# A graph layer on one Trainium2 core: the support product with nodes on partitions

## The chip, the cores and the metric

The kernel runs on one core of one Trainium2 chip, in one launch. The metric is the device time in microseconds (us); lower is better. The kernel before takes 469.74 us (median of 3 runs, 469.69 to 469.95). All arithmetic is float32, or float32 split into two rounded parts (F32R) that are multiplied in three passes.

## The reference

There are 16 graphs of 512 nodes with 128 features. A first layer maps the features by a function of their norm, averages them over the neighbours (`adj`), and maps them back; a second layer is a residual convolution, an attention-like message product and a gated unit. Each ends in a layer norm. Cut to what matters here:

```python
def _L0_gnn_ref(x, adj):
    x_tangent = logmap0(x)                                  # x * artanh(|x|) / |x|, row by row
    support_t = jnp.einsum('bij,bjd->bid', adj, x_tangent)  # the support product
    return project(expmap0(support_t))                      # support * min(tanh(n), 0.996) / n, n its row norm

x = _layernorm(x + _L0_gnn_ref(x, adj), axis=-1)
x = _layernorm(x + _L1_gnn_ref(x, adj, ...), axis=-1)

# inside _L1_gnn_ref
h = relu(bn(conv1d(xc, conv1_w)));  h = bn(conv1d(h, conv2_w, pad=8))      # 17 taps
x_conv = relu(h + xc)
s = x @ w_se.T + b_se
A = exp(-dist(s)) * adj
x_nmp = A @ relu(x @ w_msg.T + b_msg)
r, z = sigmoid(...), sigmoid(...);  nn_ = tanh(gi_n + r * gh_n)
return (1.0 - z) * nn_ + z * x
```

## The kernel before

The kernel makes 16 steps, one for each graph b (Python index b, 0 to 15; steps 1 to 14 run in a hardware loop on TensorE). Each engine has its own list of instructions, written out by hand; semaphores join them. In step b the engines do three things at once: the *main* part of graph b (convolution, distances, messages, gates), the *front* of graph n = b + 1 (the first layer), and the *tail* of graph t = b - 1 (the end of the gated unit, the last layer norm).

PSUM has eight banks of 128 x 512 float32. The ones that matter here are `bank_p` (in turn: the support product of the next graph, one third of the convolution, one gate of the gated unit), `bank_x` (in turn: the first convolution, the support in rows, the transposed first-layer result) and `bank_c` (the other two thirds of the convolution).

The front of a graph, before the change:

- GpSimd makes `xt`, the scaled rows (512 nodes as 4 tiles of 128 partitions).
- TensorE (`front_support`, L988) multiplies with `xt` stationary and `adj` moving, 4 matmuls of 128x512, so that the support lies in `bank_p` transposed: features on partitions.
- ScalarE (`front_support`, L433) copies it to `supp` in SBUF.
- TensorE (`front_rows`, L995) turns it back with 4 transposes into `bank_x`: nodes on partitions.
- ScalarE (`front_squares`, L439) squares it and sums each row; GpSimd takes the root (L347), VectorE the factor (L726, L731, L734; ScalarE's tanh L444 between them).
- VectorE (`front_y1`, L740) multiplies the rows in `bank_x` by the factor and adds x: `y1`. The layer norm, `x1_rows` and four transposes (`front_x1t`, L1001) follow.

The order on TensorE in a step: first convolution, distance features and messages (L978 to L980, which start the step), the support product, two passes of the convolution into `bank_c`, two distance tiles (L1028), the four transposes of `front_rows`, the third pass, the transposes of the tail (L1008), more passes of the convolution, two distance tiles, and then `conv_part(b, 0, ...)`, the 24 matmuls of the convolution that go to `bank_p`; after that the message product (L978 to L980, `bank_y`) and the gates. VectorE's list runs from `main_h` over `main_dab`, `tail_o`, `main_msglo`, `main_am`, `tail_y2` and `main_amlo` to `front_norm`, `front_factor` and `front_y1`.

Of the kernel before, what the change touches and what calls it, by code (L numbers as in the profile page):

```python
# [10 lines left out]
ACT = mybir.ActivationFunctionType  # L11
AX = mybir.AxisListType

B, N, D = 16, 512, 128
T = N // 128
# [20 lines left out]
WARM_UP = (6, 10, 2)  # L36
# [44 lines left out]
def build(nc, x, adj_t, w_conv2, w_gru, w_small, vectors, b_msg, rows_const, ident_in, out):  # L81
# [9 lines left out]
    with ExitStack() as ctx:  # L91
        def sem(name):
            return ctx.enter_context(nc.semaphore(name))

        def sb(name, shape, dt=F32, where=ctx):
            return where.enter_context(nc.sbuf_tensor(name, shape, dt))

        def psum(name):
            return ctx.enter_context(nc.psum_tensor(name, [128, 512], F32))
# [4 lines left out]
        bank_p = psum("bank_p")  # L104
        bank_x = psum("bank_x")
# [5 lines left out]
        adj_sb = [sb(f"adj_sb{i}", [128, T, N]) for i in range(2)]  # L111
# [6 lines left out]
        ident = sb("ident", [128, 128])  # L118
# [5 lines left out]
        art = sb("art", [128, (B + 1) * T])  # L124
        x_rows = [sb(f"x_rows{i}", [128, T, 128]) for i in range(2)]
        xt = sb("xt", [128, T, 128])
        supp = sb("supp", [128, N])
        supp_sq = sb("supp_sq", [128, T, 128])
        ss = sb("ss", [128, T])
        norm0 = sb("norm0", [128, T])  # L130
# [3 lines left out]
        fac = sb("fac", [128, T])  # L134
        y1 = sb("y1", [128, T, 128])
# [70 lines left out]
            sum_sq_done small_step root_done ln_done ln_ready art_done pool_const pad_done zeros_done  # L206
            vec_eps vec_pow vec_done filt_done conv_hi_done gru_hi_done small_lo_done conv_lo_done gru_lo_done
            xt_done pow_ns pow_v1 pow_v2 xd_done
            conv1_done se_done msg_mm ghn_mm conv2_done dist_mm supp_mm srow_mm out_mm nmp_mm
            r_mm z_mm n_mm x1t_mm  # L210
            tr_done tz_done h_done smix_done small_hi_done nn_done msg_hi_done ghn_done tatb_done exp_done
            supp_out ss_done th_done xc_hi_done nm_hi_done x1t_out
            un_done npre_done hhi_done hlo_done hsum_done shi_done slo_done q_done qhi_done da_done dadb_done
            msgv_done msglo_done gate_done o_done am_done amhi_done amlo_done norm_done rnorm_done fac_done
            y1_done st1_done mv1_done ve1_done x1_done cz_done cv_done xc_lo_done
# [1 line left out]
        S = {n: sem(n) for n in names}  # L217

        def at(b, per, k):

            return b * per + k
# [179 lines left out]
        def _(act):  # L401
# [26 lines left out]

                act.activation(table_in[:], pow_half[:, 0:1], ACT.Tanh)

            def front_support(n):
                act.wait_ge(S["supp_mm"], n + 1)
                act.activation(supp[:], bank_p[:], ACT.Copy).then_inc(S["supp_out"], 1)  # L433

            def front_squares(n):

                act.wait_ge(S["srow_mm"], n + 1)
                for t in range(T):
                    act.activation(supp_sq[:, t, :], bank_x[:, t * 128:(t + 1) * 128], ACT.Square,  # L439
                                   accum_out=ss[:, t:t + 1]).then_inc(S["ss_done"], 1)  # L440

            def front_tanh(n):
# [95 lines left out]
            def step(b, par, front=True, stored=None):  # L538

                n, t = b + 1, b - 1  # L540
                early = isinstance(b, int) and b < len(AHEAD_SUMS)
                with_logs = isinstance(b, int) and b == len(AHEAD_SUMS)
                if not (isinstance(b, int) and b < 1):
                    tail_r(t)
                    tail_z(t)
                main_h(b)
                main_mix(b)
                if not (isinstance(b, int) and b < 1):
                    tail_n(t)
                if early:  # L550
                    squares_ahead(b, 0)
                main_tab(b)
                main_msg(b)
                if front:
                    front_support(n)
                if not (isinstance(b, int) and b < 2):
                    tail_out(b - 2, par, stored)
                if early:
                    squares_ahead(b, 1)
                main_exp(b, 0)  # L560
                main_exp(b, 1)
                if front:
                    front_squares(n)
                main_amhi(b, 0)
                main_amhi(b, 1)
                main_exp(b, 2)
                main_exp(b, 3)
                if front:
                    front_tanh(n)
                if early:  # L570
                    squares_ahead(b, 2)
                main_amhi(b, 2)
                main_amhi(b, 3)
                if early:
                    squares_ahead(b, 3)
                if with_logs:
                    logs(2)
                    tanh_table()
                if front:
                    front_x1(n, 1 - par)  # L580
                main_conv_hi(b)
                main_nm_hi(b)
                if front:
                    front_x1t(n, 1 - par)
                main_ghn(b)
                if early:
                    squares_ahead(b, 4)
# [9 lines left out]
                sum_squares(x_early[i], x_early[i], 2 + i, range(T))  # L597
            act.wait_ge(S["prep_small"], 16)
            act.activation(small_hi[:], small_st[:], ACT.Copy).then_inc(S["small_hi_done"], 1)
            front_support(0)  # L600
            front_squares(0)
            filter_high(0)
            front_tanh(0)
# [31 lines left out]
        def _(dve):  # L635
# [100 lines left out]
            def front_y1(n, par):  # L736

                dve.wait_ge(S["fac_done"], n + 1)
                for t in range(T):
                    dve.scalar_tensor_tensor(y1[:, t, :], bank_x[:, t * 128:(t + 1) * 128], fac[:, t:t + 1],  # L740
                                             x_rows[par][:, t, :], ALU.mult, ALU.add).then_inc(S["y1_done"], 1)

            def stats(y, st, mv, ve, b, y_sem, y_per, st_sem, mv_sem, ve_sem, part=WHOLE):
# [231 lines left out]
        def _(pe):  # L975
# [6 lines left out]
            def front_support(n, par, loaded):  # L982


                pe.wait_ge(S[f"adj_in{par}"], loaded)
                pe.wait_ge(S["xt_done"], n + 1)
                for t in range(T):
                    last = pe.matmul(bank_p[:], xt[:, t, :], adj_sb[par][:, t, :], start=t == 0, stop=t == T - 1)  # L988
                last.then_inc(S["supp_mm"], 1)

            def front_rows(n):

                pe.wait_ge(S["supp_out"], n + 1)
                for t in range(T):
                    last = pe.transpose(bank_x[:, t * 128:(t + 1) * 128], supp[:, t * 128:(t + 1) * 128], ident[:])  # L995
                last.then_inc(S["srow_mm"], 1)

            def front_x1t(n, par):
                for t in range(T):
# [35 lines left out]
            def step(b, par, first=False, front=True, loaded=None):  # L1035

                n, t = b + 1, b - 1
# [9 lines left out]
                for k in range(T):  # L1047
                    tile = slice(k * 128, (k + 1) * 128)
# [19 lines left out]
                    pe.wait_ge(S["tz_done"], b)  # L1068
                dist(b, 1)
                if front:  # L1070
                    pe.wait_ge(S["hhi_done"], b + 1)
                    front_rows(n)
                    conv_part(b, 1, 2)
                if not first:
                    pe.wait_ge(S["msgv_done"], b + 1)
# [5 lines left out]
                    dist(b, k)  # L1081
                conv_part(b, 2, 1)
                conv_part(b, 2, 2)
                if not front:
                    pe.wait_ge(S["npre_done"], b)
                pe.wait_ge(S["slo_done"], b + 1)
                conv_part(b, 0, 0)
# [5 lines left out]
                for k in range(T):  # L1093
                    pe.wait_ge(S["amlo_done"], at(b, T, k + 1))
                    ins = passes(bank_y[:], msg_hi[:, k, :], msg_lo[:, k, :], am_hi[:, k, :], am_lo[:, k, :],
                                 start=k == 0, stop=k == T - 1)
# [22 lines left out]
            def keep_clock(count):  # L1119

                for _ in range(count):
                    pe.matmul(bank_v[:], zeros[:, 0:128], zeros[:], start=True, stop=True)

            pe.wait_ge(S["zeros_done"], 1)
            keep_clock(WARM_UP[0])
            front_support(0, 0, 16)
            pe.wait_ge(S["prep_ident"], 16)
            front_rows(0)  # L1130
            keep_clock(WARM_UP[1])
            front_x1t(0, 0)
            keep_clock(WARM_UP[2])
            pe.wait_ge(S["small_lo_done"], 1)
# [46 lines left out]
```

## Time and profile before

| what | before |
|---|---|
| time, median of 3 runs | 469.74 us |
| span of the profiled execution, first to last instruction | 468.1 us |
| around the span (median less span; the profiled execution has no time of its own) | 1.6 us |
| TensorE matmul busy | 449.7 us (96%), 2580 instructions |
| TensorE weight loads busy | 369.0 us (79%) |
| VectorE busy | 370.6 us (79%) |
| ScalarE busy | 342.5 us (73%) |
| GpSimd busy | 142.6 us (30%) |
| mean granted TensorE clock | 0.991 of full |

PE is TensorE's matmul, PEld its weight load, DVE is VectorE, ACT ScalarE, POOL GpSimd. A float32 matmul that is no transpose shows as two records (two passes, each with its own weight load), a transpose or an F32R matmul as one. A record of a matmul runs from its start to the end of its results, and the next one starts before that, so the rate of a stream is read from the distance of the starts, not from the length of a record. The records of one kind that follow one another are merged into one row, with their count. Such a row's time ends with the last record.

### The profile page before, as it was taken

How to read it: one execution, taken by the hardware profiler on the slowest of the kernel's cores; microseconds unless marked ns; L12 is line 12 of the kernel's file. 1: busy time of each engine (PE TensorE's matmuls, PEld its weight loads, DVE VectorE, ACT ScalarE, POOL GpSimd, SP SyncE). 2: the span in 40 equal slices, each digit the busy share in tenths (PEclk: the TensorE clock that was granted, in tenths of full speed). 3: DMA queues.
4: the chain of work that ended last, by engine and by line, in shares of the span. 5: the costliest groups of instructions: out<-in, count | busy, mean ns of one | idle time of the engine just before them, and what ended most of it. 6: DMA issues, size and time to landing. Idle time of an engine off the chain costs nothing.

```text
span 468.1 us, 8025 instructions
## 1 busy us (share of the span) xinstructions
PE 449.7 (96%) x2580; PEld 369.0 (79%) x2580; DVE 370.6 (79%) x1000; ACT 342.5 (73%) x821; POOL 142.6 (30%) x140
## 2 busy tenths in 40 slices
PE   7889999999999999999999999999999999999891
PEld 3349888697988879797888879798887979788880
DVE  5787588997969778696978879696977869697766
ACT  6699997788678595857859585766959585785834
POOL 2331364423223141422333142322314242232301
PEclk9999999999999999999999999999999999999996
DMA  8740702130211202030121203012121203000001
GB/s 250 244 147 1 225 1 92 27 108 0 63 74 45 90 28 107 0 118 17 45 90 45 90 0 134 0 55 79 45 90 28 107 0 108 27 22 0 25 0 45
DMA packets 29406, 31.24 MB, mean 67 GB/s; under 512 B 1232, under 2 KB 19408, under 8 KB 29264
## 3 DMA queue, kind: packets, MB, share of 16 engines
q1 hardware_dynamic: 29392, 31.08, 20.4%
q8 instruction: 5, 0.08, 0.1%
q14 instruction: 9, 0.07, 0.0%
HBM read 26.88 MB, written 4.19 MB: 66 GB/s over the span
## 4 chain that ended last, share of the span: by engine, by line
PE 86%; DVE 6%; ACT 3%; DMA 2%; issue 1%; SPq 1%; ACTq 0%; POOL 0%; DVEq 0%; POOLq 0%
PE bank_c L1022 21%; PE bank_p L988 10%; PE bank_p L1022 10%; PE bank_a L979 5%; PE bank_a L978 5%; PE bank_a L980 5%; PE bank_y L978 4%; PE bank_y L980 4%; PE bank_y L979 4%; PE bank_a L1028 3%; DMA w_st<-in_w_conv 2%; PE bank_x L1001 1%; PE bank_p L978 1%; PE bank_p L979 1%; PE bank_p L980 1%; PE bank_w L1008 1%
## 5 line engine op out<-in xcount | busy, mean ns | idle before, releaser
L988 PE MATMUL bank_p<-adj_sb,xt 128*128 128x512 f32 x128 | 58.4, 599 | 1.2 <-POOL xt L330 1.1
L519 ACT ACTIVATE am_hi<-e 128x512 fp32r<-128x512 f32 x64 | 39.0, 647 | 22.6 <-DVE e L850 22.6
L363 POOL TENSOR_TENSOR rstd<-ve,neg_half_pow 128x4 f32<-128x4 f32 (+1 forms) x17 | 16.5, 972 | 116.5 <-DVE ve L759 116.5
L452 ACT ACTIVATE x_rows<-y,nbias,rstd 128x128 f32<-128x128 f32 x64 | 26.4, 484 | 34.6 <-DVE nbias L764 34.6
L352 POOL TENSOR_TENSOR rstd<-ve,neg_half_pow 128x4 f32<-128x4 f32 x16 | 21.6, 1347 | 85.5 <-DVE ve L759 85.5
L1022 PE MATMUL bank_c<-h_hi,conv_hi 128*128 128x256 f32 x288 | 46.7, 306 | 0.3 <-DVE h_lo L814 0.3
L1022 PEld LDWEIGHTS bank_c<-h_hi,conv_hi 128*128 128x128 f32 x288 | 37.4, 189 | 7.6 <-issue 7.2
L850 DVE TENSOR_TENSOR e<-e,adj_sb 128x512 f32<-128x512 f32 x64 | 42.4, 685 | 1.1 <-ACT e L515 1.1
L988 PEld LDWEIGHTS bank_p<-adj_sb,xt 128*128 128x128 f32 x128 | 23.1, 190 | 25.1 <-issue 25.1
L515 ACT ACTIVATE e<-bank_a 128x512 f32<-128x512 f32 x64 | 34.8, 596 | 10.1 <-PE bank_a L1028 10.1
L854 DVE TENSOR_TENSOR am_lo<-e,am_hi 128x512 fp32r<-128x512 f32 x64 | 41.1, 684 | 1.0 <-ACT am_hi L519 0.9
L1022 PE MATMUL bank_c<-h_lo,conv_hi 128*128 128x256 f32 x288 | 41.1, 287 | 0.0
L1022 PE MATMUL bank_c<-h_hi,conv_lo 128*128 128x256 f32 x288 | 39.4, 281 | 0.0
L1022 PEld LDWEIGHTS bank_c<-h_hi,conv_lo 128*128 128x128 f32 x288 | 37.6, 189 | 1.4
L1022 PEld LDWEIGHTS bank_c<-h_lo,conv_hi 128*128 128x128 f32 x288 | 36.7, 189 | 0.0
L347 POOL TENSOR_TENSOR norm<-ss,pow_half 128x4 f32<-128x4 f32 x16 | 16.5, 1031 | 56.9 <-ACT supp_sq L439 56.9
L357 POOL TENSOR_TENSOR xd<-x1t,nn 128x512 f32<-128x512 f32 x15 | 19.1, 1276 | 42.4 <-ACT nn L475 42.4
L535 ACT ACTIVATE y_out<-y,nbias,rstd 128x128 f32<-128x128 f32 x64 | 26.4, 484 | 3.7 <-DVE nbias L809 3.7
L747 DVE BATCH_NORM_STATS2 st<-y 128x6 f32<-128x128 f32 x128 | 27.8, 279 | 0.1
L814 DVE TENSOR_TENSOR h_lo<-h,h_hi 128x530 fp32r<-128x530 f32 x16 | 11.7, 730 | 19.1 <-ACT h_hi L482 19.1
L465 ACT ACTIVATE tr<-bank_a,der 128x512 f32<-128x512 f32 (+1 forms) x17 | 11.2, 664 | 19.8 <-PE bank_a L980 19.8
L978 PE MATMUL bank_y<-am_hi,msg_hi 128*128 128x512 f32 x64 | 25.3, 395 | 0.0
(193 smaller groups left out, 1307.1 us busy)
## 6 DMA issues: line engine op xcount, KB each, us to landing
adj_sb<-in_adj_t SPq DMA_DIRECT2D x16, 1024.0 KB, 5.3
x_rows<-in_x SPq DMA_DIRECT2D x16, 256.0 KB, 2.9
out<-y_out SPq DMA_DIRECT2D x15, 256.0 KB, 2.4
w_st<-in_w_conv SPq DMA_DIRECT2D x1, 1088.0 KB, 8.8
gru_st<-in_w_gru SPq DMA_DIRECT2D x1, 576.0 KB, 7.9
x_early<-in_x SPq DMA_DIRECT2D x2, 256.0 KB, 7.1
bmsg<-in_b_msg SPq DMA_DIRECT2D x1, 256.0 KB, 13.6
out<-y_out SPq DMA_DIRECT2D x2, 128.0 KB, 1.8
```

The lines of the kernel that those rows point to most:

```text
L452: act.activation(x1_rows[par][:, t, :], y1[:, t, :], ACT.Identity, bias=nbias1[:, t:t + 1], scale=rstd1[:, t:t + 1]).then_inc(S["x1_done"], 1)
L515: act.activation(e[:, t, :], bank_a[t % 2][:], ACT.Exp, scale=2.0).then_inc(S["exp_done"], 1)
L519: act.activation(am_hi[:, t, :], e[:, t, :], ACT.Copy).then_inc(S["amhi_done"], 1)
L535: act.activation(y_out[par][:, k, :], y2[:, k, :], ACT.Identity, bias=nbias2[:, k:k + 1], scale=rstd2[:, k:k + 1]).then_inc(S["out_done"], 1)
L747: dve.bn_stats(st[:, t, :], y[:, t, :]).then_inc(S[st_sem], 1)
L850: dve.tensor_tensor(e[:, t, :], e[:, t, :], adj_sb[par][:, t, :], ALU.mult).then_inc(S["am_done"], 1)
L854: dve.tensor_tensor(am_lo[:, t, :], e[:, t, :], am_hi[:, t, :].bitcast(F32), ALU.subtract).then_inc(S["amlo_done"], 1)
L978: pe.matmul(out_ap, w_hi, v_hi, start=start, stop=False)
L979: pe.matmul(out_ap, w_lo, v_hi, start=False, stop=False)
L980: return pe.matmul(out_ap, w_hi, v_lo, start=False, stop=stop)
L988: last = pe.matmul(bank_p[:], xt[:, t, :], adj_sb[par][:, t, :], start=t == 0, stop=t == T - 1)
L1022: last = pe.matmul(out_ap, w[:, p, s, :], v[:, signal, s:s + columns], start=which == 0 and s == 0, stop=which == 2 and s == taps - 1)
```

## The change

The support product is made with a tile of `adj` stationary and `xt` moving, in 16 matmuls of 128x128 instead of 4 of 128x512. It then lies in `bank_p` with nodes on partitions, where ScalarE squares it and VectorE reads it for `y1`. The buffer `supp`, ScalarE's copy and TensorE's `front_rows` are gone. As `bank_p` holds the support until `y1` is made, TensorE waits for all of `y1` before the convolution goes to `bank_p`. In the stretch before step 0, the ten matmuls on zeros follow the support product directly.

```diff
-            def front_support(n):
+            def front_squares(n):
+
                 act.wait_ge(S["supp_mm"], n + 1)
-                act.activation(supp[:], bank_p[:], ACT.Copy).then_inc(S["supp_out"], 1)
-
-            def front_squares(n):
-
-                act.wait_ge(S["srow_mm"], n + 1)
                 for t in range(T):
-                    act.activation(supp_sq[:, t, :], bank_x[:, t * 128:(t + 1) * 128], ACT.Square,
+                    act.activation(supp_sq[:, t, :], bank_p[:, t * 128:(t + 1) * 128], ACT.Square,
                                    accum_out=ss[:, t:t + 1]).then_inc(S["ss_done"], 1)
...
                 main_msg(b)
-                if front:
-                    front_support(n)
...
                 for t in range(T):
-                    dve.scalar_tensor_tensor(y1[:, t, :], bank_x[:, t * 128:(t + 1) * 128], fac[:, t:t + 1],
+                    dve.scalar_tensor_tensor(y1[:, t, :], bank_p[:, t * 128:(t + 1) * 128], fac[:, t:t + 1],
                                              x_rows[par][:, t, :], ALU.mult, ALU.add).then_inc(S["y1_done"], 1)
...
                 for t in range(T):
-                    last = pe.matmul(bank_p[:], xt[:, t, :], adj_sb[par][:, t, :], start=t == 0, stop=t == T - 1)
+                    tile = slice(t * 128, (t + 1) * 128)
+                    for j in range(T):
+                        last = pe.matmul(bank_p[:, tile], adj_sb[par][:, j, tile], xt[:, j, :], start=j == 0,
+                                         stop=j == T - 1)
                 last.then_inc(S["supp_mm"], 1)
-
-            def front_rows(n):
-
-                pe.wait_ge(S["supp_out"], n + 1)
-                for t in range(T):
-                    last = pe.transpose(bank_x[:, t * 128:(t + 1) * 128], supp[:, t * 128:(t + 1) * 128], ident[:])
-                last.then_inc(S["srow_mm"], 1)
...
                 dist(b, 1)
                 if front:
-                    pe.wait_ge(S["hhi_done"], b + 1)
-                    front_rows(n)
                     conv_part(b, 1, 2)
...
-                if not front:
+                if front:
+                    pe.wait_ge(S["y1_done"], at(n, T, T))
+                else:
                     pe.wait_ge(S["npre_done"], b)
                 pe.wait_ge(S["slo_done"], b + 1)
                 conv_part(b, 0, 0)
...
             front_support(0, 0, 16)
+            keep_clock(WARM_UP[1])
             pe.wait_ge(S["prep_ident"], 16)
-            front_rows(0)
-            keep_clock(WARM_UP[1])
             front_x1t(0, 0)
```

TensorE's list in a step of the loop, before, from the support product to the convolution into `bank_p`:

```order
L988 MATMUL bank_p<-adj_sb,xt 128x512 [waits xt_done]
L988 MATMUL bank_p<-adj_sb,xt 128x512 x3
...
L1028 MATMUL bank_a<-db,da 128x512 [waits tr_done,dadb_done]
L1028 MATMUL bank_a<-db,da 128x512 [waits tz_done]
L995 MATMUL bank_x<-ident,supp 128x128 [waits supp_out,hhi_done]
L995 MATMUL bank_x<-ident,supp 128x128 x3
L1022 MATMUL bank_c<-h_lo,conv_hi 128x256 x9
L1008 MATMUL bank_w<-ident,o 128x128 [waits o_done,msgv_done]
...
L1022 MATMUL bank_p<-h_hi,conv_hi 128x258 [waits slo_done]
```

The same stretch of TensorE's list after the change (line numbers are those of the changed kernel):

```order
L982 MATMUL bank_p<-xt,adj_sb 128x128 [waits xt_done]
L982 MATMUL bank_p<-xt,adj_sb 128x128 x15
...
L1016 MATMUL bank_a<-db,da 128x512 [waits tr_done,dadb_done]
L1016 MATMUL bank_a<-db,da 128x512 [waits tz_done]
L1010 MATMUL bank_c<-h_lo,conv_hi 128x256 x9
L996 MATMUL bank_w<-ident,o 128x128 [waits o_done,msgv_done]
...
L1071 ISA
L1010 MATMUL bank_p<-h_hi,conv_hi 128x258 [waits slo_done,y1_done]
```

The transposes are gone from between the distances and the third pass, 4 matmuls have become 16 of a quarter of the columns, and the first convolution matmul into `bank_p` has a second wait, on `y1_done`.

TensorE's list ahead of step 0, before:

```order
L1124 MATMUL bank_v<-zeros 128x512 x6
L988 MATMUL bank_p<-adj_sb,xt 128x512 x4
L995 MATMUL bank_x<-ident,supp 128x128 x4
L1124 MATMUL bank_v<-zeros 128x512 x10
L1001 MATMUL bank_x<-ident,x_rows 128x128 x4
L1124 MATMUL bank_v<-zeros 128x512 x2
```

And after:

```order
L1112 MATMUL bank_v<-zeros 128x512 x6
L982 MATMUL bank_p<-xt,adj_sb 128x128 x16
L1112 MATMUL bank_v<-zeros 128x512 x10
L989 MATMUL bank_x<-ident,x_rows 128x128 x4
L1112 MATMUL bank_v<-zeros 128x512 x2
```

The ten matmuls on zeros no longer stand behind the transposes of the support and their wait for ScalarE's copy and for the identity matrix.

## Rows read from the trace of the kernel before

**Rows 1.** Busy time in one step (stretch: us, engine busy and instructions, clock).

```profile
200.98:227.77 26.79, 26.79 (x161) 22.60 (x160) 21.63 (x57) 19.28 (x44) 8.20 (x8) 1.00 0.17 59
```

**Rows 2.** Timeline of TensorE in step 7: start, us, engine, line, operation, count.

```profile
217.86 0.40 PE L978 MATMUL bank_x<-x1t_hi,small_hi 128*128 128x512 f32 x1
...
220.43 0.28 PE L980 MATMUL bank_w<-small_lo,x1t_hi 128*128 128x128 f32 x1
220.54 3.65 PE L988 MATMUL bank_p<-adj_sb,xt 128*128 128x512 f32 x8
...
226.17 0.62 PE L1028 MATMUL bank_a<-db,da 128*128 128x512 f32 x2
226.63 0.60 PE L995 MATMUL bank_x<-ident,supp 128*128 128x128 f32 x4
...
232.26 1.12 PE L1022 MATMUL bank_p<-h_hi,conv_hi 128*128 128x258 f32 x8
```

**Rows 3.** The chain that ended last, same step: start, us, what.

```profile
220.71 3.49 PE bank_p L988 x8
...
226.80 0.44 PE bank_x L995 x4
```

**Rows 4.** Timeline of VectorE in the same step.

```profile
223.77 0.83 DVE L827 SCALAR_TENSOR_TENSOR da<-q_hi,rows,ta 128x512 fp32r<-128x512 f32 x1 [0.92 <-ACT tb L509]
...
229.43 1.28 DVE L854 TENSOR_TENSOR am_lo<-e,am_hi 128x512 fp32r<-128x512 f32 x2
...
231.73 1.13 DVE L740 SCALAR_TENSOR_TENSOR y<-bank_x,fac,x_rows 128x128 f32<-128x128 f32 x4
```

**Rows 5.** Timeline of ScalarE and GpSimd in the same step.

```profile
224.23 0.60 ACT L433 ACTIVATE supp<-bank_p 128x512 f32<-128x512 f32 x1
...
226.60 1.09 ACT L515 ACTIVATE e<-bank_a 128x512 f32<-128x512 f32 x2 [0.24 <-PE bank_a L1028]
...
228.57 1.19 ACT L519 ACTIVATE am_hi<-e 128x512 fp32r<-128x512 f32 x2
228.80 1.02 POOL L347 TENSOR_TENSOR norm<-ss,pow_half 128x4 f32<-128x4 f32 x1 [3.56 <-ACT supp_sq L439]
```

**Rows 6.** Step 2: VectorE's `db`, and TensorE's distances that wait for it.

```profile
91.32 0.74 DVE L829 SCALAR_TENSOR_TENSOR db<-q_hi,rows,tb 128x512 fp32r<-128x512 f32 x1
...
92.12 0.73 PE L1028 MATMUL bank_a<-db,da 128*128 128x512 f32 x2 [0.85 <-DVE db L829]
```

**Rows 7.** `y1` and the convolution into `bank_p`, step 0 (timeline).

```profile
43.00 1.13 DVE L740 SCALAR_TENSOR_TENSOR y<-bank_x,fac,x_rows 128x128 f32<-128x128 f32 x4
...
43.28 1.12 PE L1022 MATMUL bank_p<-h_hi,conv_hi 128*128 128x258 f32 x8
```

**Rows 8.** The same, step 2: `y1` (ns min/median/max, first and last start), convolution.

```profile
L740 DVE SCALAR_TENSOR_TENSOR y<-bank_x,fac,x_rows x4: 342/342/352, 98.0 to 98.8; 128x128 f32<-128x128 f32 x4
...
98.32 1.12 PE L1022 MATMUL bank_p<-h_hi,conv_hi 128*128 128x258 f32 x8
```

**Rows 9.** Timeline of TensorE ahead of step 0.

```profile
9.89 3.67 PE L988 MATMUL bank_p<-adj_sb,xt 128*128 128x512 f32 x8 [1.09 <-POOL xt L330]
...
15.95 8.75 PE L1124 MATMUL bank_v<-zeros 128*128 128x512 f32 x20
25.67 1.49 PE L1001 MATMUL bank_x<-ident,x_rows 128*128 128x128 f32 x4 [0.97 <-ACT x_rows L452]
26.99 1.88 PE L1124 MATMUL bank_v<-zeros 128*128 128x512 f32 x4
29.21 0.47 PE L978 MATMUL bank_x<-x1t_hi,small_hi 128*128 128x512 f32 x1 [0.34 <-DVE x1t_lo L769]
```

**Rows 10.** Busy times near the end; the last columns are clock, DMA share, GB/s.

```profile
457.00:459.20 2.20, 0.14 (x1) 0.14 (x2) 1.89 (x6) 2.08 (x6) 0.00 (x0) 1.00 0.00 0
459.40:461.50 2.10, 0.83 (x3) 0.29 (x2) 1.94 (x8) 0.88 (x3) 0.00 (x0) 0.50 0.12 36
```

**Rows 11.** VectorE ahead of step 0: `norm`, timeline.

```profile
19.47 0.17 DVE L726 TENSOR_SCALAR norm<-norm 128x4 f32<-128x4 f32 x1
```

More of the change, by code:

```diff
@@ L126, in build @@
         xt = sb("xt", [128, T, 128])
-        supp = sb("supp", [128, N])
         supp_sq = sb("supp_sq", [128, T, 128])
@@ L208, in build @@
             xt_done pow_ns pow_v1 pow_v2 xd_done
-            conv1_done se_done msg_mm ghn_mm conv2_done dist_mm supp_mm srow_mm out_mm nmp_mm
+            conv1_done se_done msg_mm ghn_mm conv2_done dist_mm supp_mm out_mm nmp_mm
             r_mm z_mm n_mm x1t_mm
             tr_done tz_done h_done smix_done small_hi_done nn_done msg_hi_done ghn_done tatb_done exp_done
-            supp_out ss_done th_done xc_hi_done nm_hi_done x1t_out
+            ss_done th_done xc_hi_done nm_hi_done x1t_out
             un_done npre_done hhi_done hlo_done hsum_done shi_done slo_done q_done qhi_done da_done dadb_done
@@ L599, in _ @@
             act.activation(small_hi[:], small_st[:], ACT.Copy).then_inc(S["small_hi_done"], 1)
-            front_support(0)
             front_squares(0)
```

## The prediction

> **What bounds the kernel now.** I read the busy times by stage first. A steady step takes 26.79 us, and TensorE is busy for 26.79 of them, at full clock; VectorE is busy 21.63 and ScalarE 19.28 [rows 1]. So TensorE's list is the time, as long as nothing it waits for comes late. The timeline of TensorE then gives the places in a step [rows 2]: it begins at 217.86 with the first convolution, the support product starts at 220.54, the first distances at 226.17, the four transposes at 226.63, and the convolution into `bank_p` at 232.26, that is 14.40 us into the step. None of these rows carries an idle time. The third view is the timeline of VectorE in the same step [rows 4]: from `da` at 223.77, which waited for ScalarE, to the end of `y1` at 231.73 + 1.13 = 232.86 it has no idle time in any row. Nothing on TensorE cares about that end before; the reader is to see that it lies 0.60 us after the place where the changed kernel will ask for it.
>
> **The change part by part.** There are 15 fronts: one before step 0 and one in each of steps 0 to 14, of which the last is for graph 15; so 15 steps carry the change and the front of graph 0 lies ahead of them.
>
> *The transposes.* Four of them take 0.44 us on TensorE's chain [rows 3], or 0.11 each. They go: -0.44 a step.
>
> *The product.* Before, 8 passes take 3.49 us [rows 3], 0.436 each for 512 columns. After, there are 16 matmuls in two passes, 32 passes of 128 columns, each with a fresh stationary tile. The multiplied columns are the same (32 x 128 = 8 x 512), the weight loads are four times as many. The trace has no float32 product of this shape. Near it are two streams of 128 columns with fresh weights: the float32 transposes at 0.11, and the F32R message products, whose starts lie 0.11 apart (220.43 to 220.54) [rows 2, 3]. The transposes have the same type, but one pass. From below: a quarter of a present pass, 0.109, gives 32 x 0.109 = 3.49, no change. From above: a weight load that is not hidden behind the pass before it. What such a load costs is seen where TensorE restarts after a wait: the first two distances take 0.73 where they take 0.62 in a running stream, so 0.11 more [rows 2, 6]. That is 32 x 0.22 = 7.0 us, +3.5. I take 0.115, nearer to the streams that overlap: 3.68, or +0.2 a step. Without any wait TensorE would so win 0.44 - 0.2 = 0.24 a step.
>
> The Trainium skill bears on this term. Its page "TensorE: Matmul & The Clock Gate", section "Back-to-back issue gap", gives about 81 ns for each matmul in a stream of weight load and matmul pairs of 128 columns. The streams here run at 110 ns, so the trace does not agree. By the page the product would take 32 x 0.081 = 2.6 us, but the sum would lose only the small term of am_hi below and come to 483.3, since the wait decides.
>
> *ScalarE's copy.* It takes 0.60 us at 224.23, and ScalarE is idle for 0.24 us before the first exponential at 226.60, which waits for the distances [rows 5]. Those come from TensorE's place in its list, so the copy's going only makes that idle time longer: 0. The squares, though their data is ready earlier, stay behind the exponentials in ScalarE's list.
>
> *The new wait.* `bank_p` is free only when all four parts of `y1` are made. TensorE would reach the convolution at 232.26 - 0.44 + 0.2 = 232.0, and `y1` ends at 232.86 [rows 2, 4]. Behind the wait stand the 24 matmuls into `bank_p`, the message product and all the gates, then the next step: everything. What is before `y1` on VectorE hangs on the start of the step (first convolution, h, the distance features, `da`), so it doesn't get earlier when TensorE's middle gets shorter. What TensorE wins ahead of the wait is lost in it. Against the start at 232.26 the convolution is therefore late by 0.60 us, and by the price of the restart: in step 2 `db` ends at 91.32 + 0.74 = 92.06, the distances start at 92.12 and take 0.11 us more than in a stream, together 0.17 [rows 6]. So 0.77 a step. Step 0 has `y1` at 43.00 + 1.13 = 44.13 against 43.28, 0.85 [rows 7]; step 2 has 98.8 + 0.35 = 99.15 against 98.32, 0.83 [rows 8]; the other 13 I take like step 7. Sum: 13 x 0.60 + 0.85 + 0.83 = 9.5, and 15 x 0.17 = 2.6, together 12.1. The bounds of the restart are 0.06 and 0.35 (twice what step 2 shows): 0.9 to 5.3 instead of 2.6.
>
> *am_hi.* The distances come 0.2 us later (the longer product is ahead of them, the transposes were not). The exponentials, the squares and `am_hi` follow in ScalarE's list without a gap, and `am_hi`'s first half ends near 228.57 + 0.60 = 229.17, where VectorE's `am_lo` starts at 229.43 [rows 4, 5]. 0.26 of slack takes up the 0.2; with a product that is 0.4 longer, `y1` is late by 0.15. I take 0.05 a step, 0.8 in all, bounds 0 and 3. GpSimd's root ends at 228.80 + 1.02 = 229.82, before `am_lo` is through (230.71), and has 0.8 to spare.
>
> *After the wait* nothing comes later than TensorE needs it: VectorE's and ScalarE's work for the message product and the gates hangs on `y1` and on the convolution, and had room before. No term.
>
> *Ahead of step 0.* The front of graph 0 loses a copy and four transposes, but VectorE works on filters and norms until `norm` at 19.47 [rows 11], and the squares are long done then: 0. The ten matmuls on zeros however, 8.75 us from 15.95, now start where the product ends, 9.89 + 3.67 = 13.56 [rows 9]. So they end near 22.3 instead of 24.7, and TensorE has nothing for 3.4 us, until the first transpose at 25.67; then four transposes, and real load only from 26.99. Near the end of the trace the stretch 457.0 to 459.2 has 0.14 us of work at clock 1.00, and from 459.4 the clock is 0.50, 1.2 GHz instead of 2.4 [rows 10]. So at most 2.4 us with next to no work had passed when it fell there, and I expect the clock to fall before 27 here. Then the four passes on zeros at 26.99, 1.88 us now, take 1.7 more; 0.34 of idle time behind them takes some of it, 1.4 is left. The first six matmuls of a step take 1.4 us (from 217.86 to 220.43, less 11 of 0.11 for the messages [rows 2]) and would take as much again. Bounds 0 and 2.8; I take 1.5, since the clock should come back on the way.
>
> On this the Trainium skill has a rule, same page, Part 4: transposes do not count as activity for the clock. No row here tests it. By it the four transposes at 25.67 wouldn't help, the term would go to its upper bound, and the sum to 485.3.
>
> *The sum.* 12.1 + 0.8 + 1.5 = 14.4. The profiled execution's span is 468.1, so 482.5; 1.6 us lie around it up to the median of 469.74. Predicted: 484.1 us.
>
> **The rivals.**
>
> *A. The wait is hidden, and it gets faster.* For it: ScalarE has 0.6 us less in front of the exponentials, and the squares no longer need two crossings between the engines. If `y1` came 0.9 us earlier, the step would lose 0.24, 15 x 0.24 = 3.6 us: 466. Against it: VectorE has no idle time between `da` and `y1`, and no work of its own is removed, so nothing there can move up [rows 4]. 6 in 100. It decides from the point where `y1` ends before 232.0.
>
> *B. The weight loads are not hidden.* Each pass costs up to 0.22, the product +3.5 a step. Distances, exponentials, squares and `y1` all move with it, as they follow the product, less 0.26 of slack: 15 x (0.77 + 3.2) = 60 us and the clock's 1.5: 531; with half the price 505. For it: 32 loads of float32 tiles in a row, two passes for each, have no example here. Against it: transposes and messages run at 0.11 with such loads [rows 2, 3]. 7 in 100.
>
> *C. Nothing that can be measured.* Only if `y1` came 0.8 us earlier in most steps, so that win and restart cancel: 469.7. 3 in 100.
>
> That the change does not do what it says I leave out; the order shows the 16 matmuls and the wait.
>
> **How the numbers follow.** The forecast has 84 in 100, A 6, B 7, C 3. A change within 0.2% (0.9 us) can't be told from none. Faster 0.06, same 0.03, slower 0.91. Range of the forecast: from below, restart 0.9, no am_hi, no clock: 469.7 + 10.4 = 480; I go to 478 for a VectorE that is a little quicker when TensorE stands still. From above, 9.5 + 5.3 + 3 + 2.8 = 20.6: 490.3. So 478 to 491, which leaves A, B and C outside.
>
> **What would show it.** In the profile after: a steady step of 27.5 to 27.8 us instead of 26.79; an idle time of 0.8 to 1.1 us in front of the convolution into `bank_p`, ended by VectorE's `y1`, in 15 steps; 32 passes of the product in 3.5 to 3.9 us; VectorE without idle time from `da` to `y1`; ahead of step 0 a clock of 0.50 somewhere between 24 and 31 and a step 0 that starts 0 to 2 us later. It is wrong if `y1` ends earlier than 15.0 us into the step, if the passes start more than 0.13 us apart, or if the idle time is shorter elsewhere by what it is here.

## The result and the profile after

The changed kernel takes 482.06 us (median of 4 runs, 481.46 to 482.43); the kernel before, beside it on the same chip, 469.85 us. The ratio is 1.026, 95% interval 1.0245 to 1.0274: slower by 12.2 us. Forecast were 484.1 us, with 478 to 491 as the range. The span of the profiled execution is 480.2 us, against 468.1.

The page of the changed kernel: busy times, the chain that ended last by engine and its first lines, and the convolution into `bank_p` among the costliest groups (the last number is the idle time ahead of it and what ended it):

```profile
PE 450.3 (94%) x2900; PEld 397.4 (83%) x2900; DVE 370.5 (77%) x1000; ACT 332.8 (69%) x805; POOL 142.7 (30%) x140
...
PE 44%; DVE 32%; ACT 13%; issue 8%; DMA 2%; SPq 1%; ACTq 0%; DVEq 0%; POOL 0%; POOLq 0%
PE bank_p L1010 10%; DVE e L842 5%; PE bank_a L971 4%; PE bank_a L972 4%; PE bank_a L970 4%; DVE db L821 4%; PE bank_y L972 3%; PE bank_y L970 3%; PE bank_y L971 3%; DVE am_lo L846 3%; DVE y L732 3%; ACT tb L504 2%; ACT h L477 2%; DVE h_lo L806 2%; ACT h_hi L477 2%
...
L982 PE MATMUL bank_p<-xt,adj_sb 128*128 128x128 f32 x512 | 60.6, 277 | 1.3 <-POOL xt L329 1.2
...
L1010 PE MATMUL bank_p<-h_hi,conv_hi 128*128 128x258 f32 x128 | 19.5, 295 | 12.0 <-DVE y L732 12.0
```

TensorE's busy time has hardly changed (449.7 before), its share has fallen, and 12.0 us of idle time have come ahead of one group, ended by `y1`. The same line of the page before shows that the chain was TensorE's by 86%:

```profile
PE 86%; DVE 6%; ACT 3%; DMA 2%; issue 1%; SPq 1%; ACTq 0%; POOL 0%; DVEq 0%; POOLq 0%
```

Now it passes over to ScalarE and VectorE in each step, from `h` over `da`, `db`, the adj products and `am_lo` to `y1`. ScalarE has lost the 9.7 us of the copies, and nobody was waiting for them.

TensorE in step 7 of the changed kernel, to be read beside [rows 2] (start, us, engine, line, operation, count; in brackets the idle time ahead):

```profile
224.09 0.40 PE L970 MATMUL bank_x<-x1t_hi,small_hi 128*128 128x512 f32 x1
...
226.77 3.79 PE L982 MATMUL bank_p<-xt,adj_sb 128*128 128x128 f32 x32
230.31 1.31 PE L1010 MATMUL bank_c<-h_hi,conv_hi 128*128 128x256 f32 x9
...
232.54 0.63 PE L1016 MATMUL bank_a<-db,da 128*128 128x512 f32 x2
233.01 1.25 PE L1010 MATMUL bank_c<-h_lo,conv_hi 128*128 128x256 f32 x9
...
237.13 1.24 PE L1010 MATMUL bank_c<-h_lo,conv_hi 128*128 128x256 f32 x9
239.11 1.24 PE L1010 MATMUL bank_p<-h_hi,conv_hi 128*128 128x258 f32 x8 [0.74 <-DVE y L732]
...
251.64 0.40 PE L970 MATMUL bank_x<-x1t_hi,small_hi 128*128 128x512 f32 x1
```

VectorE and ScalarE in the same step, to be read beside [rows 4, 5]:

```profile
230.00 0.83 DVE L819 SCALAR_TENSOR_TENSOR da<-q_hi,rows,ta 128x512 fp32r<-128x512 f32 x1 [0.91 <-ACT tb L504]
...
235.65 1.28 DVE L846 TENSOR_TENSOR am_lo<-e,am_hi 128x512 fp32r<-128x512 f32 x2
...
237.93 1.13 DVE L732 SCALAR_TENSOR_TENSOR y<-bank_p,fac,x_rows 128x128 f32<-128x128 f32 x4
...
232.97 1.09 ACT L510 ACTIVATE e<-bank_a 128x512 f32<-128x512 f32 x2 [0.94 <-PE bank_a L1016]
...
234.94 1.19 ACT L514 ACTIVATE am_hi<-e 128x512 fp32r<-128x512 f32 x2
```

Count from the start of the step, 224.09. `y1` ends at 237.93 + 1.13 = 239.06, 14.97 us in; before it was 15.00. The convolution starts at 239.11, 15.02 in, where it was 14.40 before. From there to the next step are 12.53 us (12.39 before: 0.62 later in the start, and 0.12 more in the convolution's first row, 1.24 against 1.12). The step is 27.55 us long; from step 3, at 113.96, to step 15, at 444.35, the mean is 27.53, against 26.79. That is 0.74 a step.

The whole difference is there step by step, from the starts of the first convolution (L970, before L978) in each step: step 0 starts 0.03 us earlier than before; step 0 itself is 1.58 longer (28.04 against 26.46), step 1 0.74, step 2 0.98, and the 12 steps from 3 to 14 together 8.88. Step 15 starts 12.15 later, and the span is 12.1 longer.

Of the 1.58 in step 0 about 0.45 is the clock: from the start of the step to its support product are 32.40 - 29.18 = 3.22 us, and before they were 31.98 - 29.21 = 2.77. Busy times ahead of step 0 in the changed kernel (stretch; busy us and count of PE, PEld, DVE, ACT, POOL; then the granted clock, DMA share, GB/s), and then TensorE's timeline there:

```profile
22.00:24.00 2.00, 0.46 (x2) 0.00 (x0) 1.46 (x9) 1.99 (x4) 1.49 (x2) 1.00 1.01 330
24.00:26.00 2.00, 0.73 (x3) 0.38 (x3) 2.00 (x3) 1.79 (x5) 0.52 (x1) 1.00 0.98 281
26.00:28.00 2.00, 1.99 (x4) 0.98 (x5) 1.44 (x3) 1.37 (x4) 0.00 (x0) 0.51 1.05 300
28.00:30.00 2.00, 2.00 (x5) 0.91 (x4) 2.00 (x3) 1.57 (x2) 0.00 (x0) 0.63 0.49 150
```

```profile
13.71 8.75 PE L1112 MATMUL bank_v<-zeros 128*128 128x512 f32 x20
25.21 1.54 PE L989 MATMUL bank_x<-ident,x_rows 128*128 128x128 f32 x4 [2.75 <-ACT x_rows L447]
26.55 3.33 PE L1112 MATMUL bank_v<-zeros 128*128 128x512 f32 x4
29.18 0.93 PE L970 MATMUL bank_x<-x1t_hi,small_hi 128*128 128x512 f32 x1
...
32.40 3.79 PE L982 MATMUL bank_p<-xt,adj_sb 128*128 128x128 f32 x32
```

The dense work ends at 22.46, 2.75 us of idleness follow, and from 26 to past 29 the clock is at 1.2 GHz: the four passes on zeros take 3.33 us instead of 1.88 [rows 9]. They began 0.44 us earlier than before and take up the 0.34 us that was idle behind them, so step 0 starts on time; its first matmul takes 0.93 instead of 0.47.

That step 0 started on time was in part luck. The transposes at 25.21 wait for `x_rows`, the end of a list of work that begins with VectorE's filters, and these wait for the load of `w_st`. The change doesn't touch that load, but it landed 0.56 us earlier in this execution. First the kernel before (with the product of its step 0), then the changed one:

```profile
13.77 1.22 DVE L711 TENSOR_TENSOR filt<-w_st 128x1024 f32<-128x1024 f32 x1 [2.78 <-DMA w_st<-in_w_conv]
...
31.98 3.65 PE L988 MATMUL bank_p<-adj_sb,xt 128*128 128x512 f32 x8
```

```profile
13.21 1.23 DVE L703 TENSOR_TENSOR filt<-w_st 128x1024 f32<-128x1024 f32 x1 [2.04 <-DMA w_st<-in_w_conv]
```

From `filt` to the product of step 0 are 31.98 - 13.77 = 18.21 us before and 32.40 - 13.21 = 19.19 after. So the clock's fall cost 0.98 us in this execution, and 0.56 of it was hidden by the earlier landing.

### The profile page after: what moved, and what is told of

It is laid out like the page before. It is cut to its first block, busy times and chain, and to the rows that moved or that the text cites. A ratio compares the mean times of both kernels' runs of the same rounds, so it can differ in the third digit from the quotient of the medians.

```text
span 480.2 us, 8649 instructions
## 1 busy us (share of the span) xinstructions
PE 450.3 (94%) x2900; PEld 397.4 (83%) x2900; DVE 370.5 (77%) x1000; ACT 332.8 (69%) x805; POOL 142.7 (30%) x140
## 4 chain that ended last, share of the span: by engine, by line
PE 44%; DVE 32%; ACT 13%; issue 8%; DMA 2%; SPq 1%; ACTq 0%; DVEq 0%; POOL 0%; POOLq 0%
PE bank_p L1010 10%; DVE e L842 5%; PE bank_a L971 4%; PE bank_a L972 4%; PE bank_a L970 4%; DVE db L821 4%; PE bank_y L972 3%; PE bank_y L970 3%; PE bank_y L971 3%; DVE am_lo L846 3%; DVE y L732 3%; ACT tb L504 2%; ACT h L477 2%; DVE h_lo L806 2%; ACT h_hi L477 2%
## 5 line engine op out<-in xcount | busy, mean ns | idle before, releaser
L982 PE MATMUL bank_p<-xt,adj_sb 128*128 128x128 f32 x512 | 60.6, 277 | 1.3 <-POOL xt L329 1.2
L982 PEld LDWEIGHTS bank_p<-xt,adj_sb 128*128 128x128 f32 x512 | 58.4, 192 | 2.2 <-issue 2.2
L1010 PE MATMUL bank_c<-h_hi,conv_hi 128*128 128x256 f32 x288 | 41.8, 289 | 0.3 <-DVE h_lo L806 0.3
L1010 PE MATMUL bank_c<-h_lo,conv_hi 128*128 128x256 f32 x288 | 39.7, 283 | 0.0
L1010 PEld LDWEIGHTS bank_c<-h_lo,conv_hi 128*128 128x128 f32 x288 | 37.8, 189 | 1.4
L1010 PEld LDWEIGHTS bank_c<-h_hi,conv_hi 128*128 128x128 f32 x288 | 36.3, 189 | 0.4 <-DVE h_lo L806 0.4
L1010 PE MATMUL bank_p<-h_hi,conv_hi 128*128 128x258 f32 x128 | 19.5, 295 | 12.0 <-DVE y L732 12.0
L1010 PEld LDWEIGHTS bank_p<-h_hi,conv_hi 128*128 128x128 f32 x128 | 16.3, 188 | 15.1 <-DVE y L732 15.1
L739 DVE BATCH_NORM_STATS2 st<-y 128x6 f32<-128x128 f32 x128 | 27.8, 279 | 0.1
L761 DVE TENSOR_TENSOR x1t_lo<-x1t,x1t_hi 128x512 fp32r<-128x512 f32 x16 | 11.1, 693 | 21.7 <-ACT x1t L454 21.7
```

The costliest lines, as they stand in the source:

```text
L739: dve.bn_stats(st[:, t, :], y[:, t, :]).then_inc(S[st_sem], 1)
L982: last = pe.matmul(bank_p[:, tile], adj_sb[par][:, j, tile], xt[:, j, :], start=j == 0, stop=j == T - 1)
L1010: last = pe.matmul(out_ap, w[:, p, s, :], v[:, signal, s:s + columns], start=which == 0 and s == 0, stop=which == 2 and s == taps - 1)
```

## The experiments

Seven kernels ran, in two sets. In the first the kernel before took 469.91 us, in the second 469.60 us.

**The product into another bank, without the wait.** If the wait is the loss, the same product without it must be faster than the kernel before. `bank_x` is free for it: ScalarE has read the first convolution's result by then, and `y1` is read before the transposes of `front_x1t` come.

```diff
                 if front:
-                    if not first:
-                        pe.wait_ge(S["npre_done"], b)
+                    pe.wait_ge(S["hhi_done"], b + 1)
                     front_support(n, 1 - par, loaded)
...
-                        last = pe.matmul(bank_p[:, tile], adj_sb[par][:, j, tile], xt[:, j, :], start=j == 0,
+                        last = pe.matmul(bank_x[:, tile], adj_sb[par][:, j, tile], xt[:, j, :], start=j == 0,
...
-                if front:
-                    pe.wait_ge(S["y1_done"], at(n, T, T))
-                else:
+                if not first:
                     pe.wait_ge(S["npre_done"], b)
```

(and `bank_x` for `bank_p` in the squares and in `y1`)

> The new product (adj stationary) goes to bank_x, whose convolution results ScalarE has read by then, and the wait on y1 ahead of the convolution into bank_p is gone; everything else as in the changed kernel. Theory W (the wait on y1 is the whole loss, the new product and the missing transposes are a small gain): a step of 26.79 - 0.44 + 0.14 = 26.5 us, no idle time ahead of the convolution, 469.8 - 15 x 0.30 + 0.5 for the clock ahead of step 0 = 465.8 us. Rival P (the product with 32 weight loads, or the way its result is read, costs what the kernel lost): still 480 or more. Rival H (the product now waits for ScalarE's second copy of h, and that takes the wait's place): a step of 26.8 or more, 470 or more; h ends 0.33 us before the product starts, so I don't expect it.

Measured: 466.9 us (465.6 to 467.1), ratio to before 0.9932, interval 0.9918 to 0.9945. Its TensorE in step 7:

```profile
216.41 0.40 PE L970 MATMUL bank_x<-x1t_hi,small_hi 128*128 128x512 f32 x1
219.10 3.79 PE L982 MATMUL bank_x<-xt,adj_sb 128*128 128x128 f32 x32
...
230.53 1.13 PE L1010 MATMUL bank_p<-h_hi,conv_hi 128*128 128x258 f32 x8
...
242.93 0.40 PE L970 MATMUL bank_x<-x1t_hi,small_hi 128*128 128x512 f32 x1
```

The step is 26.52 us, no row has an idle time, and the convolution starts 14.12 us in, 0.28 before its old place of 14.40 and 0.9 before that of the changed kernel. Theory W, that the wait is the whole loss, holds; its rivals P (the product is the cost) and H (a new wait on h) fall. With the product in `bank_x` and the wait gone, 15 us come back, and what the transposes give beyond the price of the product, 0.27 a step, shows at last. The median is 1.1 above the 465.8 expected.

**The same, with more matmuls on zeros.** `WARM_UP` is (6, 13, 2) instead of (6, 10, 2).

```diff
-WARM_UP = (6, 10, 2)
+WARM_UP = (6, 13, 2)
```

> As e1_bank_x, and 13 instead of 10 matmuls on zeros behind the first product, so that TensorE has no 2.8 us of idleness ahead of the first transposes. Theory: the clock stays at 1.00 from 22 to 32 us and step 0 starts at about the same place but its first matmuls run at full rate: 0.4 to 0.5 us less than e1_bank_x, 465.3 us. Rival (the clock ahead of step 0 costs nothing, since other engines set the start of step 0): same time as e1_bank_x.

Measured: 465.95 us (465.84 to 466.38), ratio 0.9918 (0.9905 to 0.9932): the fastest kernel here. The clock is 1.00 in every stretch from 22 to 34 us. Its median is 0.95 below that of the kernel with 10. The profiled execution of that kernel, however, did not lose its clock at all, though TensorE stood idle for 2.41 us (busy times by stretch, clock third from the right, then the timeline):

```profile
24.00:26.00 2.00, 0.18 (x1) 0.14 (x1) 1.85 (x3) 1.79 (x5) 1.13 (x2) 1.00 0.72 232
26.00:28.00 2.00, 1.89 (x7) 0.92 (x7) 2.00 (x2) 1.51 (x5) 0.00 (x0) 1.00 1.01 311
```

```profile
25.82 1.40 PE L989 MATMUL bank_x<-ident,x_rows 128*128 128x128 f32 x4 [2.41 <-ACT x_rows L447]
```

So the median's gain is not shown by the two profiles. It fits single runs that lose the clock and others that don't: five runs spread over 1.5 us with 10 matmuls on zeros, over 0.5 us with 13. On record the three slowest of the five with 10 (466.9 to 467.14) have a mean granted clock of 0.987 to 0.988, the two fastest 0.990 and 0.993, and all five with 13 have 0.990 to 0.993. The profiles are of other runs, so this is likely and not shown.

**Only the wait, in the kernel before.** Product, copy and transposes are as before.

```diff
-                if not front:
+                if front:
+                    pe.wait_ge(S["y1_done"], at(n, T, T))
+                else:
                     pe.wait_ge(S["npre_done"], b)
```

> The kernel before with its product, copy and transposes, and only the wait on y1 put ahead of the convolution into bank_p. Theory W: what TensorE does ahead of the wait doesn't matter, so a step is as long as in the changed kernel, 27.53 us: 469.8 + 12 x 0.74 + 0.74 + 1.0 + 1.0 = 481.4 us, with an idle time of 0.4 to 0.5 us instead of 0.74. Rival (gains and losses add): the changed kernel's gain of 0.30 a step is not there, so 15 x 0.30 = 4.5 us more than the changed kernel, 486.

Measured: 481.83 us, ratio 1.0256 (1.0242 to 1.027), as theory W had it. Its TensorE in step 7:

```profile
223.32 0.40 PE L978 MATMUL bank_x<-x1t_hi,small_hi 128*128 128x512 f32 x1
226.01 3.65 PE L988 MATMUL bank_p<-adj_sb,xt 128*128 128x512 f32 x8
...
238.38 1.22 PE L1022 MATMUL bank_p<-h_hi,conv_hi 128*128 128x258 f32 x8 [0.48 <-DVE y L740]
...
250.89 0.40 PE L978 MATMUL bank_x<-x1t_hi,small_hi 128*128 128x512 f32 x1
```

The convolution starts 15.06 us in and the step is 27.57 long, as in the changed kernel (15.02 and 27.55). The idle time is 0.48 instead of 0.74: the 0.26 that TensorE saves in the changed kernel ahead of the wait is idle time there. This is nearly the whole result in one run: in the steps the wait makes the time. What the rest of the change adds is ahead of step 0, where this kernel keeps its clock (1.00 in every stretch from 22 to 34 us) and the changed one doesn't; against that, `y1` ends 0.03 us a step later here.

**Only the narrow product, in the kernel before.** 16 matmuls of 128 columns with `xt` stationary give the same transposed result.

```diff
-                    last = pe.matmul(bank_p[:], xt[:, t, :], adj_sb[par][:, t, :], start=t == 0, stop=t == T - 1)
+                    tile = slice(t * 128, (t + 1) * 128)
+                    for j in range(T):
+                        last = pe.matmul(bank_p[:, tile], xt[:, j, :], adj_sb[par][:, j, tile], start=j == 0,
+                                         stop=j == T - 1)
```

> The kernel before, its product cut into 16 matmuls of 128 columns (xt stationary as before, a quarter of an adj row block moving), copy and transposes kept: the count and size of matmuls of the changed kernel alone. Theory: 32 passes at 0.113 us instead of 8 at 0.436: +0.14 a step and nothing hides it in a kernel whose TensorE is always busy, 469.8 + 15 x 0.14 = 472 us. Rival (narrow passes cost nothing, the 0.14 is a matter of adj being stationary): 469.8. Rival (weight loads not hidden): over 500.

Measured: 471.94 us, ratio 1.0042 (1.0028 to 1.0055), 2.0 us more than before; 2.1 were expected. Its TensorE:

```profile
218.90 0.40 PE L978 MATMUL bank_x<-x1t_hi,small_hi 128*128 128x512 f32 x1
221.59 3.79 PE L990 MATMUL bank_p<-adj_sb,xt 128*128 128x128 f32 x32
...
245.84 0.40 PE L978 MATMUL bank_x<-x1t_hi,small_hi 128*128 128x512 f32 x1
```

The step is 26.94 us, 0.15 more (26.93 in most steps). The product's row is 3.79 long here as with `adj` stationary, against 3.65 for the eight wide passes [rows 2]. So the price is that of the count of passes, and which operand stood in the array made no difference.

**The changed kernel again**, as the base of the second set.

> The changed kernel unaltered, as the base of this set: 482.1 us.

Measured: 482.92 us (481.46 to 483.71), ratio 1.0277 (1.0262 to 1.0292). The profiled execution has a span of 481.9 us, 1.7 more than that of the first set, and nearly the same steady step (27.51 to 27.56 us from step 3 on). Its stretches ahead of step 0:

```profile
24.00:26.00 2.00, 0.11 (x1) 0.14 (x1) 1.77 (x3) 1.79 (x4) 1.20 (x2) 0.76 0.88 278
26.00:28.00 2.00, 2.00 (x5) 1.02 (x6) 2.00 (x2) 1.37 (x4) 0.00 (x0) 0.50 1.01 302
28.00:30.00 2.00, 2.00 (x5) 0.88 (x3) 1.43 (x3) 2.00 (x4) 0.00 (x0) 0.50 0.74 208
30.00:32.00 2.00, 2.00 (x6) 1.22 (x5) 1.89 (x2) 0.26 (x1) 0.00 (x0) 0.53 0.12 38
```

VectorE's first filter and TensorE's timeline there; the last row is cut off at 36 us:

```profile
13.89 1.23 DVE L703 TENSOR_TENSOR filt<-w_st 128x1024 f32<-128x1024 f32 x1 [2.92 <-DMA w_st<-in_w_conv]
...
25.89 1.55 PE L989 MATMUL bank_x<-ident,x_rows 128*128 128x128 f32 x4 [3.63 <-ACT x_rows L447]
...
29.87 1.42 PE L970 MATMUL bank_x<-x1t_hi,small_hi 128*128 128x512 f32 x1
...
33.89 2.33 PE L982 MATMUL bank_p<-xt,adj_sb 128*128 128x128 f32 x19
```

Here the clock is low from the stretch 24 to 26 to nearly 32 us, and the product of step 0 starts at 33.89; in the first profile of the same program it was at 32.40. Of these 1.49 us, 0.68 is the landing of `w_st` (13.89 against 13.21). From `filt` to the product are 20.00 us, where they were 19.19 and, at full clock, 18.21: the clock cost 1.8 us here, and 1.0 in the first profile.

**The changed kernel with 13 matmuls on zeros.** The edit is that of the second experiment.

> The changed kernel with 13 instead of 10 matmuls on zeros behind the first product. Theory: the clock no longer falls ahead of step 0; the two matmuls on zeros take 1.9 us again instead of 3.3, and step 0's first stage loses nothing: 0.4 to 0.5 us less than the changed kernel, 481.6. Rival (no cost in the clock's fall): same time. My forecast ahead of the change had 1.5 us for this term.

Measured: 481.55 us (481.1 to 481.8), ratio 1.0254 (1.024 to 1.0268). Its clock is 1.00 throughout, and TensorE starts step 0 so:

```profile
28.84 0.47 PE L970 MATMUL bank_x<-x1t_hi,small_hi 128*128 128x512 f32 x1 [0.34 <-DVE x1t_lo L761]
31.60 3.79 PE L982 MATMUL bank_p<-xt,adj_sb 128*128 128x128 f32 x32
```

From the start of step 0 to its product are 2.76 us, against 3.22 and 4.02 in the two profiles of the changed kernel: the clock's fall costs 0.5 and 1.3 us in that stretch alone. `filt` starts at 13.39 in this execution, so from there to the product are 18.21 us, as in the kernel before; counted so, the clock's fall costs 1.0 and 1.8. Between the medians of the set lie 1.4 us, more than the 0.4 to 0.5 that I expected: I had read them from the one profile I had, in which the earlier landing hid part of the cost. The intervals of the two ratios overlap a little, so the size is less sure than the sign.

**`y1` earlier on VectorE.** If the wait's end sets the step, each tenth by which `y1` comes earlier must come back.

```diff
-                main_am(b, par, 2)
                 if front:
                     front_factor(n)
                     front_y1(n, 1 - par)
+                main_am(b, par, 2)
                 main_am(b, par, 3)
```

> The changed kernel with VectorE making the factor and y1 ahead of its third product with adj instead of behind it. y1 then waits for ScalarE's tanh (ends near 13.2 us into the step) and ends near 14.5 instead of 15.0 us into the step. Theory W: each step gets shorter by the same 0.45 us: 482.1 - 15 x 0.45 = 475.4, idle time ahead of the convolution 0.3 instead of 0.74. Rival (the idle time is there for another reason, or the third product with adj was as urgent): no change or slower, 482 or more.

Measured: 477.06 us (476.95 to 477.87), ratio 1.0162 (1.0148 to 1.0176). Its step 7:

```profile
221.88 0.40 PE L970 MATMUL bank_x<-x1t_hi,small_hi 128*128 128x512 f32 x1
...
234.85 0.21 ACT L439 ACTIVATE th<-norm 128x4 f32<-128x4 f32 x1
...
235.36 1.13 DVE L732 SCALAR_TENSOR_TENSOR y<-bank_p,fac,x_rows 128x128 f32<-128x128 f32 x4
236.54 1.23 PE L1010 MATMUL bank_p<-h_hi,conv_hi 128*128 128x258 f32 x8 [0.38 <-DVE y L732]
...
249.03 0.40 PE L970 MATMUL bank_x<-x1t_hi,small_hi 128*128 128x512 f32 x1
```

`y1` ends at 236.49, 14.61 us in, 0.36 earlier than in the changed kernel; the convolution starts 14.66 in and the step is 27.15 long, 0.38 shorter. 15 x 0.38 = 5.7; between the medians lie 482.92 - 477.06 = 5.9, with the clock's spread ahead of step 0 in both. I had expected 0.45 a step: VectorE's reciprocal and factor stand between the tanh and `y1` with their own delays.

## Why the prediction was right, and where it was off

- *What bounds it, and the new wait.* Right. (The count of fronts is off by one: one before step 0 and one in each of steps 0 to 14 are 16. The sum rightly takes 15 steps.) I had the price from two places: how far `y1` ends behind the convolution's old start (0.60), and a restart (0.17). Measured: `y1` ends 14.97 us in, TensorE starts 0.05 later and its first row is 0.12 longer, again 0.17. It is the same in the other steps: 0.05 to 0.06, and 0.10 to 0.12. 0.57 + 0.17 = 0.74 a step, against 0.77 forecast. Step 0 without its clock and step 2 were longer by 1.1 and 0.98; forecast were 1.02 and 1.00.
- *What TensorE wins ahead of the wait is lost in it.* Right, and shown by the kernel with nothing but the wait: 481.83 us.
- *The product.* Its 32 passes start 0.111 apart (226.77 to 230.31, 3.54 us); I had 0.115 and 3.68. The price over the wide passes is 0.14 a step where I had 0.2, shown by itself by the narrow product. As the wait swallows it, the error changed nothing. The Trainium skill's 81 ns for each matmul of 128 columns ("TensorE: Matmul & The Clock Gate", section "Back-to-back issue gap") does not fit this stream either; the measurement decides.
- *ScalarE's copy.* Right: the idle time ahead of the exponentials went from 0.24 to 0.94 us.
- *am_hi.* I had 0.05 a step, 0.8 in all. It was nothing: `y1` ended 0.03 earlier in the step than before. The exponentials started 8.88 us in, where they were at 8.74, so the product's 0.14 stayed inside the 0.26 of slack. That slack was not the only one: in the kernel with nothing but the narrow product, where the exponentials start 8.89 in, `y1` ended 15.14 in, 0.14 later. There the transposes of the tail came 10.44 us into the step instead of 10.29, and VectorE's `tail_y2`, which reads them, started 11.07 in instead of 10.97. The changed kernel has these transposes at 10.00. The prediction did not look at that place. It also had as a sign of being wrong that `y1` ends earlier than 15.0 us into the step; at 14.97 it does, by the 0.03 that these earlier transposes are likely to give, and the cause of the loss is untouched.
- *Ahead of step 0.* That the clock would fall, and why, was right; the size is no constant. I charged 1.5 us, 1.4 of it for the four passes on zeros. In the first profile the passes took 1.45 us more, and 0.34 of idle time behind them took some of that, as I had it. The net came to only 0.4, because the transposes stood 0.46 earlier than before (25.21 against 25.67). That was luck: it comes from the landing of `w_st`, not from the change. Counted from that landing the fall of the clock cost 1.0 us in the first profile, 1.1 in that of the kernel with `y1` earlier (from the first filter at 13.32 to the product at 32.65 are 19.33, against 18.21) and 1.8 in the second profile of the changed kernel. The 1.5 lies among these. What I had not thought of is that both the clock's cost and the landing move from one execution to the next; two profiles of the same program differ by 1.7 us in span. The bound of 2.8 gives 484.1 + 1.3 = 485.4, where the prediction has 485.3.
- *The sum.* Forecast 12.1 + 0.8 + 1.5 = 14.4; in the profile 11.7 for the wait, 0 for am_hi and 1.0 for the clock, less 0.6 for the earlier landing, 12.1. Most of the error of 2.0 us is am_hi, the landing, and a clock term at the low end of what it can be.
- *What would show it.* The step came as told (27.53, within 27.5 to 27.8), and so did the 32 passes (3.54 us from start to start), VectorE's full list from `da` to `y1` and a clock near 0.5 between 24 and 31. Step 0 started 0.03 us earlier, just outside the 0 to 2 us later. The idle time ahead of the convolution is 0.74 a step, a little below the 0.8 to 1.1 I gave: I had counted from the place where the next matmul would start (237.13 + 1.07 = 238.20, which gives 0.91), and the view counts from the end of the last record (238.37).

Of the rivals, A and C fall with the idle time and the result, B with the passes' 0.111 us. Not tested: whether transposes count as activity for the clock, the rule of the Trainium skill's page "TensorE: Matmul & The Clock Gate", Part 4. The four transposes at 25.21 did not keep the clock up in one execution, and in the kernel with the product in `bank_x` four of them stood in the same place of the list, at 25.82, and the clock stayed. Neither run separates them from what stood around them.

## What to carry to other kernels

When a copy is removed by letting its reader read the source itself, the source is held longer. Ask who writes that buffer next, how far into its list, and where the last reader ends; here the answer, 0.60 us too late in most of the 15 steps, stood in the profile before. On an engine that is always busy a saving ahead of such a wait is worth nothing, while the same saving with the buffer placed in a bank that is free long enough was worth 3 to 4 us. A stretch that keeps the clock up must be placed by time, not by its place in the list. And before a difference ahead of the loop is put down to the change, look when the first loads landed in each of the two executions.

## What the runs showed of the hardware

- A float32 product runs in two passes, and a pass of 128 columns with a fresh weight load starts every 0.111 us: four times as many loads cost 4% of the product (3.79 against 3.65 us), whichever operand is stationary.
- A wait that ended cost TensorE 0.05 to 0.06 us to the next start, and the first row behind it took 0.10 to 0.12 us more, in the steps of the changed kernel as in the one place of the kernel before. The weight load goes with the wait: in step 7 it starts at 239.11, with the first matmul, where it started at 232.15 before, 0.11 ahead of the first matmul at 232.26.
- Ahead of step 0 the clock fell to 1.2 GHz in some executions and not in others: with 2.41 us of idleness ahead of the transposes it stayed in one, with 2.75 it was low from 26 to past 29, with 3.63 from the stretch 24 to 26 to nearly 32. Four or five runs of a program with such a gap spread over 0.9 to 2.3 us, those with three more matmuls on zeros over 0.5 to 0.7 us.
- The load of `w_st` landed at another time in each execution: in the nine profiles VectorE's first filter starts between 13.21 and 13.95 us, and the first layer of graph 0 moves with it. From there to the product of step 0 are 18.2 us in every profile whose clock stayed up.
